# Short scans, a rearranged middle and a bank freed later: one change to a graph-attention and scan kernel

## The chip, the cores and the metric

The kernel runs on one Trainium2 chip, on all 8 NeuronCores, as one launch. Each core works on 2 of the 16 batches and never talks to the others. The metric is device microseconds of the slowest core, median of the runs. The engines are PE (TensorE), DVE (VectorE), ACT (ScalarE), POOL (GpSimd) and SP, which only issues loads and stores here.

## The reference, cut to what matters

Two residual layers act on `x` of shape 16 x 128 x 128. The first is a graph attention with 4 rounds over typed edges. The second, which the change touches, is a gated convolution with a clipped state recurrence:

```python
xr, gate = jnp.split(x @ W_in.T, 2, axis=-1)
xr = xr + t_emb[:, None, :]
xc = conv_general_dilated(xr, W_conv, ... 4 taps, causal, depthwise) + b_conv
xc = silu(xc)
xn = layernorm(xc) * ln_g + ln_b
Bm, Cm, dt = jnp.split(xn @ W_xproj.T, 3, axis=-1)
dt = jnp.tanh(dt @ W_dt.T + b_dt) * 0.01
Ad = 1.0 + dt * -jnp.tanh(A_log)
Bd = Bm * jnp.minimum(norm(xn), 1.0)

def step(h, inputs):                       # 16 states x 256 channels, 128 steps
    h = jnp.clip(h * ad[:, :, None] + bd[:, :, None] * xt[:, None, :], -10.0, 10.0)
    return h, jnp.einsum('bd,bdh->bh', ct, h)
y = ys + D * xn
return y * silu(gate) @ W_out.T
```

## The kernel before

Everything is kept in SBUF, and the order of each engine's work is written out by hand, with semaphores between the engines. A core has B = 2 batches. The attention is 8 slots (4 rounds x 2 batches). Then comes the middle: convolution, normalization and projections. Last are the scans.

**The scans.** The recurrence is divided by the running product of the decays, `inv`, so that a step becomes a clipped sum. 16 states x 256 channels of a batch are 32 groups of 128 rows; 4 groups are a unit, and there are 16 units, 8 per batch. `E` holds x times B for a unit (made by DVE for units 0, 9 and 10, by ACT for 5 to 7 and 12 to 15, by POOL for the rest). For a unit, PE's `upper(u)` takes the running sums of `E` with the triangle `TRI` into a PSUM bank, and adds the upper bound, which depends on time alone, from `Y3`. ACT copies the result to `HI`. PE's `lower(u)` then adds minus twice the bound to the bank. DVE's `scan(u)` runs `v = min(max(v, lower), upper)` along time (L996), one instruction over the 4 groups of 128 steps, 512 columns. POOL's `weigh(u)` multiplies by `CR` (L284; unit 15 on DVE), and PE's `collect(u)` sums over the states. So that the one instruction starts each of its four groups afresh, the first column of every group holds the exact first state, and a bound of 1e30 in row 64 of `Y3` resets the state there. The first states come from `first_inputs`, `first_inputs_everywhere` and `first_factors` on PE, `own_group` and `first_states` on DVE, `FIRST` on ACT, and the constants `GMASK` and `REPEYE`.

**Banks.** `scan_bank(u)` is bank (u + 2) mod 4. Banks 2 and 3 hold the convolutions of batches 0 and 1 before that, banks 0 and 1 the products of the gate. `upper(u)` waits until the bank is free:

```python
if u >= NBANKS:
    pe.wait_ge(s["v_ready"], u - NBANKS + 1)
elif u < B:
    pe.wait_ge(s["xs_ready"], u + 1)
else:
    pe.wait_ge(s["gate_ready"], u - B + 1)
```

`xs_ready` comes from `silu_product(b)` on DVE, `gate_ready` from `silu_gate(b)` (the second comes from batch 1 and frees bank 1, that of unit 3).

**The order around the change.** On PE: `convolve(0)`, `turn(7)`, `context(7)`, `turn_convolved(0)`, `gate(0)`, `project(0)`, `convolve(1)`, `turn_decay(0)`, `gate(1)`, `turn_products(0)`, four idle matmuls, `first_factors(0)`, and then the loop over units, with the work of the `side` table between them. In the loop `lower(u - 1)` stands behind `upper(u)`. On DVE the preparation of batch 1 (`projections`, `normed`, `step_times_a`, `decay`, `inverse_decay`, `products`, `input_weights`) stands between `scan(0)` and `scan(3)`. On ACT `upper(u)` (the copy to `HI`) alternates with the parts of `E` (`outer_states`), `keep_rows`, `step_size` and others. `causal(b)` makes `MT`, which `skip_part(b)` waits for on PE, together with `XD` from POOL's `skip(b)`. After unit 14 the tail is: scan, `weigh`, `collect`, `gate`, `project_out`, `result` and a store.

Of the kernel before, what the change touches and what calls it, by code (L numbers as in the profile page):

```python
# [17 lines left out]
ALU = mybir.AluOpType  # L18
# [38 lines left out]
RESET = 1e30  # L57
RESET_ROW = 64
# [26 lines left out]
def build_program(nc, xT, adj, w128, mask, rows, ind, bits, small, w16, out):  # L85
    with ExitStack() as ctx:  # L86
# [100 lines left out]
        GMASK = sb("GMASK", [P, NST])  # L187
        REPEYE = sb("REPEYE", [P, P])
        FIRST = sb("FIRST", [1, B, 2, P])
        XSEL = sb("XSEL", [P, B, OC, NST])  # L190
        UNEG = sb("UNEG", [P, B, NGRP])
        UCUT = sb("UCUT", [P, B, NGRP])
# [16 lines left out]
        def row(name, a=0, b=None):  # L209
# [19 lines left out]
            y3_blank repeye_ready first_rows_ready reset_ready gmask_ready xfirst_product xsel_ready xrep_product first_product uneg_ready ucut_ready start_ready  # L229
# [9 lines left out]
        CONV_BANK, PROJ_BANK = (2, 3), (6, 7)  # L239
        ONE, SIGNS = consts[0:1, 0:1], consts[0:1, 1:3]  # L240
# [3 lines left out]

        def first_columns(b):

            return HI[:, b * UPB:(b + 1) * UPB, :].rearrange("p u (g t) -> p (u g) t", t=S)[:, :, 0]
# [18 lines left out]
        def rest(b):  # L266

            return bank[4 + b][0:IROWS, 256:256 + S]

# [37 lines left out]
        def _(pe):  # L307
# [183 lines left out]
            def condition(b):  # L491

                mm(bank[CONV_BANK[b]][:, 0:DI], steps, TE[:, b, :], True, False)

            def convolve(b):

                pe.wait_ge(s["x1_ready"], b + 1)
                for k in range(TAPS):
                    x = mm(bank[CONV_BANK[b]][:, 0:DI], X1[:, b, k:k + S], WIN4[:, k, :], False, k == TAPS - 1)
                x.then_inc(s["conv_product"], 1)  # L500
# [33 lines left out]
            def upper(u):  # L534

                if u >= NBANKS:
                    pe.wait_ge(s["v_ready"], u - NBANKS + 1)
                elif u < B:
                    pe.wait_ge(s["xs_ready"], u + 1)
                else:  # L540
                    pe.wait_ge(s["gate_ready"], u - B + 1)
# [10 lines left out]
                if u == 0:  # L552
                    pe.wait_ge(s["reset_ready"], B + 1)
# [38 lines left out]
            def first_inputs(b):  # L592

                pe.wait_ge(s["xn_ready"], b + 1)
                for c in range(OC):
                    x = mm(bank[6 + b][:, 64 + c:65 + c], XN[0:1, b, c * P:(c + 1) * P], ONE)
                x.then_inc(s["xfirst_product"], 1)

            def first_inputs_everywhere(b):

                pe.wait_ge(s["xsel_ready"], b + 1)
                pe.wait_ge(s["repeye_ready"], 1)
                mm(bank[6 + b][:, 128:128 + NGRP], REPEYE[:],
                   XSEL[:, b].rearrange("p c g -> p (c g)")).then_inc(s["xrep_product"], 1)

            def first_factors(b):

                pe.wait_ge(s["first_rows_ready"], 2 * (b + 1))
                mm(bank[6 + b][:, 192:194], FIRST[:, b, 0, :], SIGNS)
                mm(bank[6 + b][:, 194:196], FIRST[:, b, 1, :], SIGNS).then_inc(s["first_product"], 1)  # L610

            def rows_of_bc(b):
                pe.wait_ge(s["ct_ready"], b + 1)
                pe.wait_ge(s["start_ready"], b + 1)
# [814 lines left out]
```

## Time and profile before

| what | value |
|---|---|
| median of 3 runs | 98.05 us (98.01 to 98.3) |
| the profiled execution's time | 98.27 us |
| its span, core 7 | 96.4 us |
| spans of the eight cores | 94.5 to 96.4 us |
| PE busy | 89.2 us (93% of the span) |
| DVE busy | 66.1 us (69%) |
| ACT busy | 39.9 us (41%) |
| POOL busy | 36.6 us (38%) |

The time of the execution is 1.9 us above the span of its slowest core. All times in the rows are counted from the start of core 7's span. Busy time of a matmul overlaps with that of the next, so starts say more than durations. Slices of the page, 2.4 us each, show PE and DVE together:

```profile
PE   5999997989999999999999999999999999999480
PEld 2447886868888879886876689876867897875240
DVE  4421479686869668695277687979997768565931
ACT  6003103342333433233344569995755667342000
POOL 3000100010690000000022079999799965596500
PEclk9999999999999999999999999999999999999965
```

### The profile page before, as it was taken

The page shows a single profiled execution, that of the slowest core. Times are in us where ns is not written, and L with a number is a line of the kernel's source. Part 1 is how long each engine was busy: PE and PEld are TensorE (multiplying, and loading weights), DVE is VectorE, ACT ScalarE, POOL GpSimd, SP SyncE. Part 2 cuts the span into 40 slices and gives each one's busy share as a digit, 9 for nine tenths or more (in the row PEclk, how much of TensorE's full clock was granted, in tenths as well). Part 3 has the DMA queues.
Part 4 walks back from the last instruction along what each step waited for, and adds up shares of the span by engine and source line. Part 5 has one row for each costly group of instructions (what it writes and reads, how often), then busy time and mean ns, then how long its engine had stood idle before and what let it go on. Part 6 is the DMA issues. An engine that isn't in the chain of part 4 may idle for free.

```text
span 96.4 us, 2002 instructions; the slowest of 8 cores (94.5 to 96.4 us)
## 1 busy us (share of the span) xinstructions
PE 89.2 (93%) x734; PEld 68.3 (71%) x734; DVE 66.1 (69%) x186; ACT 39.9 (41%) x124; POOL 36.6 (38%) x53
## 2 busy tenths in 40 slices
PE   5999997989999999999999999999999999999480
PEld 2447886868888879886876689876867897875240
DVE  4421479686869668695277687979997768565931
ACT  6003103342333433233344569995755667342000
POOL 3000100010690000000022079999799965596500
PEclk9999999999999999999999999999999999999965
DMA  2997289600000000000000000000000000000100
GB/s 50 190 228 226 42 231 332 169 2 3 0 0 0 7 0 3 0 0 7 0 0 0 0 0 0 0 3 7 0 0 3 0 7 0 0 0 0 34 0 27
DMA packets 2092, 3.79 MB, mean 39 GB/s; under 512 B 257, under 2 KB 1298, under 8 KB 2082
## 3 DMA queue, kind: packets, MB, share of 16 engines
q1 hardware_dynamic: 1648, 3.29, 12.6%
q10 hardware_dynamic: 434, 0.36, 1.9%
q8 instruction: 6, 0.10, 0.4%
q14 instruction: 4, 0.03, 0.1%
HBM read 3.52 MB, written 0.13 MB: 38 GB/s over the span
## 4 chain that ended last, share of the span: by engine, by line
PE 80%; DVE 12%; issue 3%; POOLq 1%; POOL 1%; ACT 0%; DVEq 0%
PE banks L309 77%; DVE ES L767 3%; POOLq L86 1%; DVE V L996 1%; PE banks L410 1%; DVE PP L695 1%; POOL root L1283 1%; DVE XC L695 1%; DVE ia L911 0%; DVE XN L695 0%; DVE st L864 0%; DVE XS L695 0%; DVE EL L695 0%; PE banks L523 0%; ACT TH L1073 0%
## 5 line engine op out<-in xcount | busy, mean ns | idle before, releaser
L996 DVE TENSOR_TENSOR_SCAN V<-banks,HI 128x512 f32<-128x512 f32 x16 | 19.4, 1215 | 5.9 <-PE banks L309 5.7
L284 POOL TENSOR_TENSOR HI<-V,CR 128x512 f32<-128x512 f32 x15 | 19.5, 1300 | 5.4 <-DVE V L996 5.3
L309 PE MATMUL banks<-TRI,E 128*128 128x128 f32 x128 | 17.8, 282 | 0.0
L309 PEld LDWEIGHTS banks<-TRI,E 128*128 128x128 f32 x128 | 15.7, 191 | 1.2 <-issue 0.8
L1073 ACT ACTIVATE HI<-banks 128x508 f32<-128x508 f32 x16 | 9.4, 589 | 10.3 <-PE banks L309 10.3
L309 PE MATMUL banks<-idle 128*128 128x512 bf16 x26 | 9.6, 509 | 1.0 <-DVE idle L697 1.0
L1073 ACT ACTIVATE E<-XN,BT 128x96 f32<-128x96 f32 (+1 forms) x32 | 10.0, 377 | 0.0
L309 PE MATMUL banks<-Y,BITS 128*128 128x512 bf16 x32 | 9.7, 379 | 0.3 <-DVE Y L695 0.2
L767 DVE TENSOR_REDUCE ES<-banks 128x128 f32<-128x512 f32 x8 | 5.5, 692 | 5.5 <-PE banks L309 5.4
L1283 POOL TENSOR_TENSOR root<-root_of,consts 128x1 f32<-128x1 f32 x2 | 1.1, 562 | 21.0 <-DVE root_of L692 21.0
L309 PE MATMUL banks<-XC,W 128*128 128x128 f32 x44 | 8.9, 285 | 0.0
L279 POOL TENSOR_TENSOR E<-XN,BT 128x512 f32<-128x512 f32 x6 | 6.4, 1075 | 2.9 <-DVE banks L695 2.9
L1073 ACT ACTIVATE PT<-banks 128x128 f32<-128x128 f32 x8 | 2.2, 276 | 11.8 <-PE banks L410 11.8
L309 PEld LDWEIGHTS banks<-XC,W 128*128 128x128 f32 x44 | 6.7, 191 | 0.2
L309 PE MATMUL banks<-HI,W 128*32 128x128 f32 x128 | 5.4, 287 | 1.3 <-POOL HI L284 1.3
L309 PEld LDWEIGHTS banks<-idle 128*128 128x128 bf16 x26 | 3.1, 134 | 4.6 <-issue 3.1
L309 PEld LDWEIGHTS banks<-HI,W 128*32 128x32 f32 x128 | 3.1, 110 | 3.6 <-POOL HI L284 1.8
L1073 ACT ACTIVATE VT<-banks,pvb,pv 128x128 f32<-128x128 f32 x8 | 3.6, 453 | 4.2 <-PE banks L309 4.2
L1073 ACT ACTIVATE EX<-EL,nmax 128x128 f32<-128x128 f32 x8 | 3.2, 402 | 3.5 <-DVE nmax L776 3.5
L309 PE MATMUL banks<-XT,W 128*128 128x128 f32 (+1 forms) x22 | 4.5, 284 | 0.0
L1073 ACT ACTIVATE U<-banks 128x128 f32<-128x128 f32 x8 | 2.2, 277 | 4.6 <-PE banks L309 4.6
L309 PE MATMUL banks<-PP,AREP 128*98 128x128 f32 x16 | 3.6, 308 | 0.5 <-DVE PP L695 0.5
(178 smaller groups left out, 175.0 us busy)
## 6 DMA issues: line engine op xcount, KB each, us to landing
ROWS<-rows SPq DMA_DIRECT2D x1, 912.0 KB, 6.5
W<-w SPq DMA_DIRECT2D x2, 256.0 KB, 4.4
W<-w SPq DMA_DIRECT2D x1, 512.0 KB, 7.6
W<-w SPq DMA_DIRECT2D x2, 192.0 KB, 5.9
W<-w SPq DMA_DIRECT2D x1, 320.0 KB, 6.8
W<-w SPq DMA_DIRECT2D x1, 288.0 KB, 3.5
XT<-xT ACTq DMA_DIRECT2D x1, 128.0 KB, 3.8
ADJ<-adj ACTq DMA_DIRECT2D x1, 128.0 KB, 4.8
```

The source lines that it names most:

```text
L86: with ExitStack() as ctx:
L279: return e.tensor_tensor(E[:, u, first * P:(first + groups) * P].rearrange("p (g n c) -> p g n c", n=NST, c=CG), x4, b4, ALU.mult)
L284: return e.tensor_tensor(HI[:, u, :].rearrange("p (g t) -> p g t", g=GU), V[:, u % NV, :].rearrange("p (g t) -> p g t", g=GU), CR[:, u // ...
L309: return nc.tensor.matmul(o, a, b, start=start, stop=stop, **k)
L410: nc.tensor.transpose(bank[U_BANK[n % B]][:, TP], PR[:, n, :], ident).then_inc(s["p_turned"], 1)
L695: return nc.vector.scalar_tensor_tensor(out=o, in0=a, scalar=sc, in1=b, op0=op0, op1=op1)
L767: nc.vector.tensor_reduce(ES[:, n, :], banks[:, 0:TYPES, cols(n % B)].rearrange("p k j -> p j k"), AX.X, ALU.max).then_inc(s["es_ready"], 1)
L996: nc.vector.tensor_tensor_scan(V[:, u % NV, :], scan_bank(u), HI[:, u, :], 0.0, ALU.max, ALU.min).then_inc(s["v_ready"], 1)
L1073: return nc.scalar.activation(o, i, f, bias=bias, scale=scale, **k)
L1283: tt(root[:, 0, b:b + 1], root_of[:, 0, b:b + 1], consts[:, 3:4], ALU.pow).then_inc(s["norm_root"], 1)
```

## The change

1. `scan(u)` is four instructions of 128 columns, each from a state of zero. The first states, the reset row and all that served them are gone, on all engines, and so are the four idle matmuls ahead of unit 0. `HI` is copied in full.
2. The convolution of batch b goes to the upper half of bank 4 + b, and `upper(0)` and `upper(1)` no longer wait for `xs_ready`. `condition(0)` stands before `values(7)` and waits for nothing; `turn_convolved(0)` stands before `context(7)`; `condition(1)` behind it.
3. `turn_decay(0)` stands between the third and the fourth tap of `convolve(1)`.
4. On DVE `silu_gate(0)` moves from before `step_times_a(0)` to behind `inverse_decay(0)`, `silu_gate(1)` from before `centre(1)` to behind `scan(1)`. `left_over(0)` and `all_parts(0)` move ahead of `growth(0)`, with the halves of `E` of unit 0 between them.
5. On ACT `first_part(0)` and `running_sums(0)` stand before `conv_tanh(1)`, `second_part(0)` before `gate_tanh(1)`.
6. On PE `lower(0)` stands before `upper(1)`, behind `turn_convolved(1)`. POOL's first `E` waits for the second half of DVE's.

```diff
-        CONV_BANK, PROJ_BANK = (2, 3), (6, 7)
+        PROJ_BANK = (6, 7)
+        def convolved(b):
+
+            return bank[4 + b][:, DI:2 * DI]
...
-                elif u < B:
-                    pe.wait_ge(s["xs_ready"], u + 1)
-                else:
+                elif u >= B:
                     pe.wait_ge(s["gate_ready"], u - B + 1)
...
+            condition(0)
             values(last)
-            pe.wait_ge(s["es_ready"], SLOTS)
-            condition(0)
             convolve(0)
             turn(last)
             kept_context(last)
+            turn_convolved(0)
+            context(last)
             condition(1)
-            context(last)
-            turn_convolved(0)
             gate(0)
             project(0)
-            convolve(1)
+            convolve(1, 0, 3)
             turn_decay(0)
-            first_inputs(0)
+            convolve(1, 3, TAPS)
+            turn_products(0)
             gate(1)
-            first_inputs_everywhere(0)
-            turn_products(0)
-            stay_warm(WARM[5], 2)
-            first_factors(0)
...
-            side = {0: lambda: turn_convolved(1), 1: lambda: (project(1), rows_of_bc(0)), 2: lambda: (weights_everywhere(0), linear_part(0), first_inputs(1)),
-                    3: lambda: (turn_decay(1), first_inputs_everywhere(1)), 4: lambda: turn_products(1), 5: lambda: (skip_part(0), add_linear(0)),
-                    6: lambda: first_factors(1), 7: lambda: (rows_of_bc(1), collects(0, 3)),
+            side = {0: lambda: (turn_convolved(1), lower(0)), 1: lambda: (project(1), rows_of_bc(0)), 2: lambda: (weights_everywhere(0), linear_part(0)),
+                    3: lambda: turn_decay(1), 4: lambda: turn_products(1), 5: lambda: (skip_part(0), add_linear(0)),
+                    7: lambda: (rows_of_bc(1), collects(0, 3)),
...
-                if u >= 1:
+                if u >= 2:
                     lower(u - 1)
...
-                if u % UPB == 0:
-                    v.wait_ge(s["start_ready"], u // UPB + 1)
-                nc.vector.tensor_tensor_scan(V[:, u % NV, :], scan_bank(u), HI[:, u, :], 0.0, ALU.max, ALU.min).then_inc(s["v_ready"], 1)
+                for g in range(GU):
+                    x = nc.vector.tensor_tensor_scan(V[:, u % NV, cols(g)], scan_bank(u)[:, cols(g)], HI[:, u, cols(g)], 0.0, ALU.max, ALU.min)
+                x.then_inc(s["v_ready"], 1)
...
-            silu_gate(0)
             step_times_a(0)
             decay(0)
             inverse_decay(0)
-            own_group(0)
+            silu_gate(0)
             products(0)
             silu_product(1)
             input_weights(0)
-            outer_dve(0)
+            outer_half(0)
+            left_over(0)
+            outer_half(1)
+            all_parts(0)
             growth(0)
-            left_over(0)
-            first_states(0)
-            all_parts(0)
             output_weights(0)
             spread(1)
             moments(1)
             variance(1)
-            silu_gate(1)
             centre(1)
             scan(0)
...
             scan(1)
-            own_group(1)
+            silu_gate(1)
             products(1)
...
             squares(0)
+            first_part(0)
+            running_sums(0)
             conv_tanh(1)
-            first_decays(0)
-            running_sums(0)
-            first_part(0)
-            first_inputs(0)
+            second_part(0)
             gate_tanh(1)
-            second_part(0)
             outer_states(0, 0, 4)
...
-            pool.wait_ge(s["rest_ready"], 1)
+            pool.wait_ge(s["e_dve_ready"], 2)
             outer_pool(1)
```

The order of instructions shows two places on which much rests. On PE, before, from `upper(2)` to `turn_decay(1)` (`TRI,E` are sums of a unit, `Y,BITS` its bounds, `BCR` the products for the weights and the linear part):

```order
L309 MATMUL banks<-TRI,E 128x128 [waits e_pool_ready,gate_ready]
L309 MATMUL banks<-TRI,E 128x128 x3
L309 MATMUL banks<-Y,BITS 128x512
L309 MATMUL banks<-Y,BITS 128x512 [waits hi_ready]
L309 MATMUL banks<-BCR,SMALL 128x128 [waits bc_kept]
L309 MATMUL banks<-BCR 128x128 [waits at_ready]
L309 MATMUL banks<-consts,XN 128x1 [waits xn_ready]
L309 MATMUL banks<-consts,XN 128x1
L309 MATMUL banks<-TRI,E 128x128 [waits e_pool_ready,gate_ready]
L309 MATMUL banks<-TRI,E 128x128 x3
L309 MATMUL banks<-Y,BITS 128x512
L309 MATMUL banks<-Y,BITS 128x512 [waits hi_ready]
```

And on PE in the changed kernel, from the products with `BCR` on:

```order
L300 MATMUL banks<-BCR,SMALL 128x128 [waits bc_kept]
L300 MATMUL banks<-BCR 128x128 [waits at_ready]
L300 MATMUL banks<-TRI,E 128x128 [waits e_pool_ready,gate_ready]
L300 MATMUL banks<-TRI,E 128x128 x3
L300 MATMUL banks<-Y,BITS 128x512
L300 MATMUL banks<-Y,BITS 128x512 [waits hi_ready]
L516 MATMUL banks<-IDENT,ia 48x128 [waits ia_ready]
```

Unit 3 still waits for the second `gate_ready` here; only the two small products with `XN` have gone from before it.

On DVE, before, from the end of batch 0's preparation to the second scan (`GATE` is `silu_gate(1)`):

```order
L692 TENSOR_SCALAR root_of<-mv 128x1 [waits moments_ready]
L695 SCALAR_TENSOR_TENSOR GATE<-GATE,banks 128x256 [waits gate_tanh]
L695 SCALAR_TENSOR_TENSOR CEN<-XS,mv,ROWS 128x256
L996 SCALAR_TENSOR_TENSOR V<-banks,HI 128x512 [waits start_ready,lo_product]
L695 SCALAR_TENSOR_TENSOR PRJ<-banks,root,PB 128x48 [waits affine_ready,proj_product,norm_root]
L695 SCALAR_TENSOR_TENSOR XN<-CEN,root,ROWS 128x256 [waits centred,norm_root]
L689 TENSOR_TENSOR tha<-th,nA 128x16 [waits na_ready,th_ready]
L692 TENSOR_SCALAR adec<-tha 128x16 [waits tha_ready]
L911 RECIPROCAL ia<-adec 128x48 [waits a_ready]
L996 SCALAR_TENSOR_TENSOR V<-banks,HI 128x512 [waits lo_product]
```

And on DVE in the changed kernel, from `tha` of batch 1 on:

```order
L653 TENSOR_TENSOR tha<-th,nA 128x16 [waits na_ready,th_ready]
L656 TENSOR_SCALAR adec<-tha 128x16 [waits tha_ready]
L865 RECIPROCAL ia<-adec 128x48 [waits a_ready]
L933 SCALAR_TENSOR_TENSOR V<-banks,HI 128x128 [waits lo_product]
L933 SCALAR_TENSOR_TENSOR V<-banks,HI 128x128 x3
L659 SCALAR_TENSOR_TENSOR GATE<-GATE,banks 128x256 [waits gate_tanh]
L872 SCALAR_TENSOR_TENSOR inv<-banks,zero 48x128 [waits zeroed,ia_turned]
L933 SCALAR_TENSOR_TENSOR V<-banks,HI 128x128 [waits lo_product]
L933 SCALAR_TENSOR_TENSOR V<-banks,HI 128x128 x3
```

`GATE` has moved from before the first scan of a unit to behind the second, past the whole of `tha`, `adec` and `ia`.

## Rows read from the trace of the kernel before

**Rows 1.** Cores: span and mean granted clock.

```profile
core 4: 94.5 us, clock 0.989
...
core 7: 96.4 us, clock 0.979
```

**Rows 2.** Chain of waits of core 7, in time: start us, us, what.

```profile
57.31 0.38 PE banks L309
...
67.18 4.51 PE banks L309 x32
...
72.17 16.53 PE banks L309 x184
...
88.73 1.24 DVE V L996
```

**Rows 3.** Groups by shape: count, busy us, mean ns, idle before.

```profile
L996 DVE TENSOR_TENSOR_SCAN V<-banks,HI 128x512 f32<-128x512 f32 x16 | 19.4, 1215 | 5.9 <-PE banks L309 5.7
...
L918 DVE TENSOR_TENSOR_SCAN inv<-banks,zero 48x128 f32<-48x128 f32 x2 | 0.8, 412 | 0.6 <-PE banks L523 0.6
```

**Rows 4.** DVE in time, 51 to 67: start us, us, instruction, idle before.

```profile
51.52 0.41 DVE L695 SCALAR_TENSOR_TENSOR GATE<-GATE,banks 128x256 f32<-128x256 f32 x1
...
52.27 0.45 DVE L911 RECIPROCAL ia<-adec 128x48 f32<-128x48 f32 x1
...
53.74 0.41 DVE L918 TENSOR_TENSOR_SCAN inv<-banks,zero 48x128 f32<-48x128 f32 x1
54.07 0.39 DVE L695 SCALAR_TENSOR_TENSOR XS<-TH,banks 128x256 f32<-128x256 f32 x1
54.58 0.17 DVE L689 TENSOR_TENSOR BT<-PRJ,banks 128x16 f32<-128x16 f32 x1
...
59.27 1.22 DVE L996 TENSOR_TENSOR_SCAN V<-banks,HI 128x512 f32<-128x512 f32 x1 [0.56 <-PE banks L309]
60.41 0.24 DVE L695 SCALAR_TENSOR_TENSOR PRJ<-banks,root,PB 128x48 f32<-128x48 f32 x1
...
61.11 0.26 DVE L689 TENSOR_TENSOR tha<-th,nA 128x16 f32<-128x16 f32 x1
...
61.98 1.16 DVE L996 TENSOR_TENSOR_SCAN V<-banks,HI 128x512 f32<-128x512 f32 x1
...
65.50 0.17 DVE L689 TENSOR_TENSOR BT<-PRJ,banks 128x16 f32<-128x16 f32 x1 [0.18 <-PE banks L529]
...
66.81 0.27 DVE L689 TENSOR_TENSOR MT<-banks,TRI 128x128 f32<-128x128 f32 x1
```

**Rows 5.** PE in time, 50 to 71.

```profile
50.21 0.65 PE L309 MATMUL banks<-WXC,XST 128*128 128x48 f32 x4
...
62.06 1.16 PE L309 MATMUL banks<-TRI,E 128*128 128x128 f32 x8
...
63.48 0.27 PE L523 MATMUL banks<-IDENT,ia 128*48 128x128 f32 x1
...
69.57 0.60 PE L309 MATMUL banks<-consts,FIRST 1*128 1x2 f32 x4
```

**Rows 6.** ACT in time, 52 to 61.

```profile
52.69 0.38 ACT L1073 ACTIVATE TH<-banks 128x256 f32<-128x256 f32 x1 [0.54 <-PE banks L309]
...
56.10 1.16 ACT L1073 ACTIVATE E<-XN,BT 128x96 f32<-128x96 f32 x4
57.72 0.59 ACT L1073 ACTIVATE HI<-banks 128x508 f32<-128x508 f32 x1 [0.47 <-PE banks L309]
...
60.68 0.21 ACT L1073 ACTIVATE th<-PRJ 128x16 f32<-128x16 f32 x1
```

**Rows 7.** POOL in time, 68 to 76.

```profile
68.36 1.27 POOL L284 TENSOR_TENSOR HI<-V,CR 128x512 f32<-128x512 f32 x1 [0.55 <-DVE V L996]
...
75.23 0.72 POOL L1278 TENSOR_TENSOR XD<-XQ,ROWS 128x256 f32<-128x256 f32 x1
```

**Rows 8.** PE by stretches, core 6, then core 7: length, busy, instructions, granted clock, DMA.

```profile
93.00:94.00 1.00, 0.17 (x2) 1.00 0.00 0
...
92.00:93.00 1.00, 0.90 (x10) 0.65 0.00 0
```

More of the change, by code:

```diff
@@ L186, in build_program @@
         Y3 = sb("Y3", [P, B, S], BF16)
[L187 to L192, printed above, removed]
         BT = sb("BT", [P, B, NST])
@@ L228, in build_program @@
             th_ready tha_ready a_ready ia_ready ia_turned inv_ready p1_ready rest_ready p2_ready y3_ready
-            y3_blank repeye_ready first_rows_ready reset_ready gmask_ready xfirst_product xsel_ready xrep_product first_product uneg_ready ucut_ready start_ready
+            y3_blank
             inv_turned at_ready bt_ready ct_ready bc_turned bc_kept mt_product mt_ready cr_product cr_ready xd_ready xq_ready
@@ L491, in condition, with convolve @@
             def condition(b):
[L493 to L500, printed above, removed]
+                mm(convolved(b), steps, TE[:, b, :], True, False)
+            def convolve(b, first=0, last=TAPS):
+                if first == 0:
+                    pe.wait_ge(s["x1_ready"], b + 1)
+                for k in range(first, last):
+                    x = mm(convolved(b), X1[:, b, k:k + S], WIN4[:, k, :], False, k == TAPS - 1)
+                if last == TAPS:
+                    x.then_inc(s["conv_product"], 1)
             def turn_convolved(b):
@@ L590, in skip_part @@
                     mm(y_half(b, c), XD[:, b, c * P:(c + 1) * P], ident, True, False)
[L592 to L610, printed above, removed]
             def rows_of_bc(b):
                 pe.wait_ge(s["ct_ready"], b + 1)
-                pe.wait_ge(s["start_ready"], b + 1)
                 nc.tensor.transpose(bank[6 + b][0:NST, 0:S], BT[:, b, :], ident)
@@ L848, in _ @@
                 row_maximum(n)
-                if n == 1:
-                    nc.vector.memset(bound_sel[RESET_ROW:RESET_ROW + 1, 1, :], 1.0).then_inc(s["reset_ready"], 1)
-                    v.wait_ge(s["y3_blank"], 1)
-                    for b in range(B):
-                        nc.vector.memset(Y3[RESET_ROW:RESET_ROW + 1, b, 0:1], RESET).then_inc(s["reset_ready"], 1)
                 if n in folds:
@@ L879, in silu_product @@
                 v.wait_ge(s["conv_tanh"], b + 1)
-                stt(XS[:, b, :], TH[:, b, :], 1.0, bank[CONV_BANK[b]][:, 0:DI], ALU.add, ALU.mult).then_inc(s["xs_ready"], 1)
+                stt(XS[:, b, :], TH[:, b, :], 1.0, convolved(b), ALU.add, ALU.mult).then_inc(s["xs_ready"], 1)
             def silu_gate(b):
@@ L967, in outer_dve @@
                 v.wait_ge(s["xn_ready"], u // UPB + 1)
-                if u == 0:
-                    for first in (0, GU // 2):
-                        outer(nc.vector, 0, first, GU // 2).then_inc(s["e_dve_ready"], 1)
-                else:
-                    outer(nc.vector, u).then_inc(s["e_dve_ready"], 1)
+                outer(nc.vector, u).then_inc(s["e_dve_ready"], 1)
             def causal(b):
@@ L1128, in conv_tanh @@
                 act.wait_ge(s["conv_product"], b + 1)
-                a_(TH[:, b, :], bank[CONV_BANK[b]][:, 0:DI], ACT.Tanh, scale=0.5).then_inc(s["conv_tanh"], 1)
+                a_(TH[:, b, :], convolved(b), ACT.Tanh, scale=0.5).then_inc(s["conv_tanh"], 1)
             def turned(b):
@@ L1171, in upper @@
                 act.wait_ge(s["hi_product"], u + 1)
-                a_(HI[:, u, :].rearrange("p (g t) -> p g t", t=S)[:, :, 1:],
-                   scan_bank(u).rearrange("p (g t) -> p g t", t=S)[:, :, 1:], ACT.Copy).then_inc(s["hi_ready"], 1)
+                a_(HI[:, u, :], scan_bank(u), ACT.Copy).then_inc(s["hi_ready"], 1)
             def outer_states(b, first, count):
@@ L1182, in outer_states @@
                     a_(o, x, ACT.Copy, scale=BT[:, b, n:n + 1]).then_inc(s["e_act_ready"], 1)
-            def first_decays(b):
-                act.wait_ge(s["ia_ready"], b + 1)
-                a_(FIRST[:, b, 1, :].rearrange("p (n c) -> p n c", c=CG), ia3[0:1, b, 0, :].rearrange("p (n o) -> p n o", o=1).broadcast_to((1, NST, CG)),
-                   ACT.Copy, scale=CLIP).then_inc(s["first_rows_ready"], 1)
-            def first_inputs(b):
-                act.wait_ge(s["cap_root"], b + 1)
-                act.wait_ge(s["bt_ready"], b + 1)
-                a_(FIRST[:, b, 0, :].rearrange("p (n c) -> p n c", c=CG), BT[0:1, b, :].rearrange("p (n o) -> p n o", o=1).broadcast_to((1, NST, CG)),
-                   ACT.Copy, scale=root[0:1, 1, b:b + 1]).then_inc(s["first_rows_ready"], 1)
             conv_tanh(0)
@@ L1228, in _ @@
             running_sums(1)
-            first_inputs(1)
             upper(5)
```

33 lines of the change are left out of this document (4 added, 29 removed).

## The prediction, made before the changed kernel was run

> **What bounds the kernel now.** I read the spans first: the eight cores differ by 1.9 us, and the slowest, core 7, starts its late stages later than the rest and ends at a mean granted clock of 0.979 [rows 1]. Every core's chain of waits has the same shape. From the first upper bound of the scans at 57.31 to 88.7 the chain is TensorE (PE) nearly without a break: the stretch that starts at 67.18, then 16.53 us from 72.17, then the scan of unit 14 and the tail [rows 2]. The only break is 0.2 us ahead of 67.18, where PE waits for `MT`. So in the last 40 us an edit counts if it moves PE's start, takes work from PE, makes PE wait, or lengthens the tail. VectorE (DVE) is nearly as full between 59 and 73: it is the engine that a longer scan hits.
>
> **The price of a split scan.** One scan of 512 columns takes 1215 ns; the one scan of 128 columns in the trace (48 partitions, also one PSUM and one SBUF operand) takes 412 ns [rows 3]. But DVE's next instruction starts 0.33 us after that scan's start (53.74 to 54.07), and 1.14 us after a long one's (59.27 to 60.41) [rows 4]. Four short ones thus hold DVE 4 x 0.33 = 1.32 us instead of 1.14, and end 3 x 0.33 + 0.41 = 1.40 us after their start instead of 1.22: **+0.18 us a unit** both ways. Bounds: nothing, if the overlap between like scans is perfect; 4 x 0.41 - 1.22 = +0.42, if they do not overlap. I take 0.18, since it comes from starts of the same form with real successors. The Trainium skill ("VectorE: DVE Perf Modes", the section on the trn2 errata) speaks against this edit: a fixed latency of about 150 cycles is paid per instruction, so tiles should have 512 elements or more. By its figure, an estimate, three more instructions cost 0.47 us a unit, more than my upper bound, and with five such scans on the path the sum below would grow by about 1.5 us.
>
> **The middle, as far as unit 0.** `condition(0)` no longer waits for `ES`, so the first convolution starts some 0.2 us sooner. That is lost at once: `turn_convolved(0)` now stands ahead of `context`, `condition(1)` and `gate(0)`, waits for `XS`, and holds all three up. `project(0)` starts at 50.2 as now [rows 5]. `silu_gate(0)` leaves DVE's path (0.33 us, 51.52 to 51.85), so `ia` starts at 51.95 instead of 52.27 and ends at 52.4. PE takes its turn after three taps, at 52.45, instead of 52.77; `own_group` is gone, and the running product starts at 52.8 instead of 53.74 [rows 4]: 0.95 us sooner. On ScalarE (ACT), though, `p` and `TRI` now stand ahead of the second `TH`. With `p` from 53.23, and 0.2 and 0.3 us for the two, `TH` starts at 53.7 instead of 52.69 [rows 6], `XS` of batch 1 at 54.1 (now 54.07) and `BT` at 54.45 (now 54.58). Of the 0.95 us, 0.1 is left there. After it come half of `E`, `left_over`, the other half and `Y3` (starts 54.7, 55.0, 55.2 and 55.6); the four instructions of the first states are not there any more. So PE's first upper bound starts at 56.2 instead of 57.31: 1.1 us sooner.
>
> **Unit 0's lower bound first.** It needs `HI` from ACT. There `p` (55.3), `TH` of the gate (55.5) and four parts of `E` (from 55.75; four take 1.16 us and hold ACT 1.06) come before it, so `HI` runs from 56.8 to 57.4 instead of from 57.72 [rows 6]. PE waits for it, and starts unit 1 at 57.65, against 57.74 now. The gain of PE is back to 0.1 us; what has gained is the first scan, at 57.85 instead of 59.27 [rows 4]. Unit 2 starts at 59.4, 0.25 us sooner.
>
> **The step that decides: who frees bank 1.** Before unit 3, `upper` waits for the second `gate_ready`, as bank 1 holds the gate's product of batch 1. Now `silu_gate(1)` gives it at 58.3, far ahead of PE's arrival at 62.06 [rows 5]. In the changed kernel it stands behind `scan(1)`. The way there: ACT's `th` of batch 1 follows `HI` of unit 1, `BCR` and two parts of `E` and starts at 60.4 (now 60.68 [rows 6]); `tha` at 60.6 instead of 61.11; from `tha` to the scan 0.87 us as now, so `scan(1)` at 61.5 instead of 61.98 [rows 4]. Then 1.32 for the four scans and 0.41 for the gate: free at 63.2. PE, which has lost `first_inputs(1)` and got here early, would be ready at 61.3. It **waits 1.9 us**, and unit 3 starts at 63.25 instead of 62.06: **+1.2 us**. Behind it in PE's queue are `lower(2)` and `turn_decay(1)`, at 64.7 instead of 63.48 [rows 5]. DVE's `products(1)` waits for that turn, and `scan(2)` is queued behind it, though its product will be ready. So `BT` of batch 1 starts at 66.65 (now 65.50), `MT` at 67.95 (now 66.81), and PE goes on with `skip_part(0)` at 68.35 instead of 67.18: +1.15.
>
> **From there to the end.** PE gets back 0.53 us from `first_factors(1)` (69.57 to 70.10) [rows 5] and 0.3 us from the wait for `start_ready` ahead of `rows_of_bc(1)`: +0.3. But GpSimd (POOL) has the other road. `weigh(3)` waits for `scan(3)`, which ends at 69.55, and starts at 69.7 instead of 68.36; from there POOL has no idle time until `skip(1)` at 75.23, so that ends at 77.3 instead of 75.96 [rows 7]. PE's `skip_part(1)`, now at 76.84, waits for it: **+0.5 us**, and PE is full from there until unit 14. In the tail the scans of units 14 and 15 follow each other, each longer by 0.18 and each waited for: +0.36. The sum without any change of clock is 0.5 + 0.36 = **+0.9 us**. Hidden: `REPEYE` on POOL and `GMASK` on DVE (early, off this stretch), `FIRST` on ACT, the 508 or 512 columns of `HI`. With the cover of the four idle matmuls gone, PE has three gaps instead of none: about 1.0 us before unit 0, 0.8 before its lower bound, and 1.9 before unit 3.
>
> **The clock.** On core 7 PE stood still for 1.29 us at 90.1 and worked lightly on either side; the granted clock was 0.65 on average between 92 and 93, so it fell from 2.4 to 1.2 GHz within that microsecond [rows 8]. The gap before unit 3 is longer than that one, and it comes with two others in the 7 us before. I take the clock to fall on at least one of the late cores. No row shows how long it stays low; at the lower level a microsecond of PE work takes two. Between unit 3's start and `skip_part(0)` lie 4.6 us of PE work with 0.5 us of slack, so the price is between nothing and 4.1 us. I take 2 us of work at the lower level, less the slack: +1.5.
>
> **Forecast.** +0.9 + 1.5 = +2.4 us on the profiled execution's 98.27, so 100.7; that execution is 0.2 above the median of 98.05, so I say **100.4 us**. Chance 0.47.
>
> **Rivals.**
> - *The wait, but no fall of the clock* on the core that ends last: +0.9, 98.95. For it: core 6 has the same chain, gap and all, 0.4 us earlier, and still had the full clock between 93 and 94 [rows 8]. Chance 0.27.
> - *The wait costs more*: short scans at the upper bound (+0.24 more each for scans 1, 2, 3, 14 and 15, +1.2), or a fall at an early gap as well: 101.6 to 103. Against it: the start of `XS` 0.33 us after the short scan's. Chance 0.10. The errata section named above leads here, to some 101.9.
> - *The gate comes in time* (the other side). If `silu_gate(1)` ends by 61.3, PE starts unit 3 at 61.25 (-0.8), is held only by `MT` (at 66.1, -0.7) and by POOL's `skip(1)` (75.6), and comes to `skip_part(1)` 1.2 sooner; with the tail's 0.36 the time is 0.85 lower: 97.2. It needs ACT and DVE, from the running product on, to be 1.9 us ahead of my walk. Between the two the end follows unit 3's start one for one, so the sign turns where that start is 62.35. My steps are sums of starts that the trace shows, so an error of 0.9 us is unlikely. Chance 0.08.
> - *No measurable change*: an error of that size, or short scans for nothing and no fall of the clock: 98.05. Chance 0.08.
>
> A measurement here can tell about 0.3% (0.3 us) from no change. Faster 0.08, same 0.08, slower 0.84 (0.47 + 0.27 + 0.10). The range has to leave out no more than 2 in 10: from 98.6, below the case without a fall, to 101.7, with the first part of the costlier case.
>
> **What would show it.** In the changed profile: unit 3's first `TRI` product 1 to 2 us after the product of `BCR`, released by the `GATE` of DVE; idle time of DVE ahead of the second `inv` above 1 us; short scans of about 0.41 us that start 0.33 apart; the first upper bound 1.1 us sooner but unit 1 at its old place; a granted clock below 1 after about 63. If unit 3 follows the `BCR` product at once, the walk through ACT is wrong, and with it the sign.

## The result: 100.41 us, 2.4% slower

The changed kernel takes 100.41 us (median of 4 runs, 99.87 to 100.88), the kernel before 98.03 us beside it: a ratio of 1.0238, with a 95% interval of 1.0155 to 1.0321. One of the four executions, of 100.88 us, was in a slower state of the chip, and the ratio leaves it out. The profiled execution took 100.27 us, with a span of 98.3 us, where the one before had 98.27 and 96.4. The cores come first, as span and mean granted clock:

```profile
core 0: 96.6 us, clock 0.993
...
core 2: 97.0 us, clock 0.960
core 3: 98.3 us, clock 0.961
core 4: 96.5 us, clock 0.992
```

The answer to [rows 1] is that there are now two kinds of core: 0, 1, 4 and 6 near 0.99, and 2, 3, 5 and 7 at 0.96. Core 3, the slowest, is one of the second kind. Its PE in time, from the first projection to `skip_part(1)` (start us, us, instruction, idle before and its releaser):

```profile
49.24 0.54 PE L300 MATMUL banks<-WXC,XST 128*128 128x48 f32 x4
...
54.16 1.21 PE L300 MATMUL banks<-TRI,E 128*128 128x128 f32 x8 [1.11 <-DVE E L270]
55.21 0.38 PE L300 MATMUL banks<-Y,BITS 128*128 128x512 bf16 x1
...
56.45 0.39 PE L300 MATMUL banks<-Y,BITS 128*128 128x512 bf16 x1 [0.64 <-ACT HI L1008]
56.67 1.05 PE L300 MATMUL banks<-TRI,E 128*128 128x128 f32 x8
...
58.37 1.06 PE L300 MATMUL banks<-TRI,E 128*128 128x128 f32 x8
...
60.12 0.38 PE L300 MATMUL banks<-BCR 16*128 16x128 f32 x2
62.30 1.22 PE L300 MATMUL banks<-TRI,E 128*128 128x128 f32 x8 [1.79 <-DVE GATE L659]
...
64.38 1.92 PE L300 MATMUL banks<-TRI,E 128*128 128x128 f32 x8
...
69.17 0.68 PE L300 MATMUL banks<-IDENT,XD 128*128 128x128 f32 x4 [0.52 <-issue]
...
78.14 0.71 PE L300 MATMUL banks<-IDENT,XD 128*128 128x128 f32 x4 [0.15 <-POOL XD L1192]
```

These rows stand against [rows 5]. PE meets three gaps, 1.11, 0.64 and 1.79 us, and the third, ahead of unit 3, ends when DVE gives the gate's product. The eight `TRI` products of unit 4 then take 1.92 us where others take 1.05 to 1.06: TensorE is at its lower level. DVE over the same stretch, for [rows 4]:

```profile
55.99 1.07 DVE L659 SCALAR_TENSOR_TENSOR CEN<-XS,mv,ROWS 128x256 f32<-128x256 f32 x1
56.98 1.35 DVE L933 TENSOR_TENSOR_SCAN V<-banks,HI 128x128 f32<-128x128 f32 x4
...
58.60 1.21 DVE L659 SCALAR_TENSOR_TENSOR XN<-CEN,root,ROWS 128x256 f32<-128x256 f32 x1
59.73 0.26 DVE L653 TENSOR_TENSOR tha<-th,nA 128x16 f32<-128x16 f32 x1
...
60.62 1.30 DVE L933 TENSOR_TENSOR_SCAN V<-banks,HI 128x128 f32<-128x128 f32 x4
61.84 0.40 DVE L659 SCALAR_TENSOR_TENSOR GATE<-GATE,banks 128x256 f32<-128x256 f32 x1
64.62 0.41 DVE L872 TENSOR_TENSOR_SCAN inv<-banks,zero 48x128 f32<-48x128 f32 x1 [2.38 <-PE banks L516]
```

`GATE` runs from 61.84, behind the four scans of unit 1, and unit 3 starts 0.06 us after it ends. Behind it DVE itself stands idle for 2.38 us, since what it needs next is queued behind PE's wait.

The clock is read from PE by stretches (length, busy and count, granted clock, DMA). On core 3:

```profile
61.00:62.00 1.00, 0.00 (x0) 1.00 0.00 0
62.00:63.00 1.00, 0.70 (x6) 1.00 0.00 0
63.00:64.00 1.00, 1.00 (x7) 0.63 0.00 0
64.00:65.00 1.00, 1.00 (x5) 0.50 0.00 0
65.00:66.00 1.00, 1.00 (x7) 0.50 0.03 8
66.00:67.00 1.00, 1.00 (x5) 0.67 0.00 0
```

and on core 0, across the same gap:

```profile
62.00:63.00 1.00, 0.18 (x1) 1.00 0.00 0
63.00:64.00 1.00, 1.00 (x9) 1.00 0.00 0
```

On core 3 the clock is at 0.5, the lower of its two levels (1.2 GHz), for some 3.4 us right behind the wait, and then back at 2.4; on core 0 it doesn't move. How many cores fall differs between executions: in the one of 100.54 us seven of the eight have a mean clock of 0.959 to 0.966. The same work takes more time on the one than on the other, and nothing else differs: counted from the start of `project(0)` the eight cores agree within 0.02 us as far as unit 3.

So the time is best told in moments counted from `project(0)` on each core, in us. Each column is the start of a group of PE's rows: the `TRI` products of a unit, the two `IDENT,XD` turns; the last is the end of DVE's last `OUT`.

| | unit 0 | unit 1 | unit 2 | unit 3 | `skip_part(0)` | `skip_part(1)` | last `OUT` |
|---|---|---|---|---|---|---|---|
| before | 5.77 | 7.53 | 9.45 | 11.85 | 16.97 | 26.63 | 43.69 (core 7 44.21) |
| after, cores 0, 1, 4, 6 | 4.92 | 7.43 | 9.14 | 13.06 | 18.32 | 27.30 | 44.90 |
| after, core 3 | 4.92 | 7.43 | 9.14 | 13.06 | 19.93 | 28.90 | 47.04 |

The other three cores whose clock fell end at 46.53, 46.44 and 46.03. `project(0)` itself starts at 48.5 to 49.9 us of a core's span, and before at 48.8 to 50.2: that is the order in which the cores come to their data, and which core happens to be late in one execution moves a span by some tenths.

### The profile page after: what moved, and what is told of

Read it like the earlier page. It is cut to its first block, busy times and chain, and to the rows that moved or that the text cites. A ratio compares the mean times of both kernels' runs of the same rounds, so it can differ in the third digit from the quotient of the medians.

```text
span 98.3 us, 1975 instructions; the slowest of 8 cores (96.4 to 98.3 us)
## 1 busy us (share of the span) xinstructions
PE 86.9 (88%) x710; PEld 66.1 (67%) x710; DVE 69.0 (70%) x222; ACT 38.6 (39%) x120; POOL 36.3 (37%) x52
## 4 chain that ended last, share of the span: by engine, by line
PE 63%; DVE 17%; issue 8%; POOL 6%; ACT 3%; DVEq 0%; POOLq 0%
PE banks L300 62%; DVE V L933 7%; POOL HI L275 3%; DVE XN L659 2%; DVE banks L659 2%; ACT E L1008 1%; POOL XQ L1186 1%; PE banks L401 1%; POOL XD L1192 1%; DVE HI L275 1%; DVE ES L731 1%; DVE Z L659 1%; ACT TH L1008 1%; POOL root L1197 1%; PE banks L516 1%
## 5 line engine op out<-in xcount | busy, mean ns | idle before, releaser
L933 DVE TENSOR_TENSOR_SCAN V<-banks,HI 128x128 f32<-128x128 f32 x64 | 21.4, 398 | 3.3 <-PE banks L300 3.3
L300 PE MATMUL banks<-TRI,E 128*128 128x128 f32 x128 | 18.6, 291 | 2.9 <-DVE GATE L659 1.8
L300 PEld LDWEIGHTS banks<-TRI,E 128*128 128x128 f32 x128 | 16.8, 201 | 4.8 <-issue 2.3
L1008 ACT ACTIVATE HI<-banks 128x512 f32<-128x512 f32 x16 | 9.5, 594 | 13.4 <-PE banks L300 13.1
L300 PE MATMUL banks<-Y,BITS 128*128 128x512 bf16 x32 | 10.6, 407 | 0.8 <-ACT HI L1008 0.6
L300 PE MATMUL banks<-idle 128*128 128x512 bf16 x22 | 7.7, 486 | 1.0 <-DVE idle L661 1.0
```

What stands on the lines that cost most here:

```text
L300: return nc.tensor.matmul(o, a, b, start=start, stop=stop, **k)
L933: x = nc.vector.tensor_tensor_scan(V[:, u % NV, cols(g)], scan_bank(u)[:, cols(g)], HI[:, u, cols(g)], 0.0, ALU.max, ALU.min)
L1008: return nc.scalar.activation(o, i, f, bias=bias, scale=scale, **k)
```

## The experiments

Ten kernels ran, in three jobs with their own runs of the kernel before (98.08, 97.96 and 98.15 us). The first theory was the prediction's: the order of the gate makes a wait of PE, the wait makes the clock fall, and the short scans are the smaller part. Its rival was that the short scans, or the removed first states, carry the loss.

**The gate's place, in the changed kernel.** `silu_gate(1)` goes back ahead of `centre(1)`.

```
             variance(1)
+            silu_gate(1)
             centre(1)
...
             scan(1)
-            silu_gate(1)
             products(1)
```

> The changed kernel with silu_gate(1) on VectorE back ahead of centre(1) (bank 1 free early). Theory (TensorE's wait of 1.8 us for the second gate ahead of unit 3 is the core of the loss, and the fall of the clock follows from that gap): the wait is gone, unit 3 starts 1.5 to 2 us sooner, no core falls below full clock before the tail, and the time is 97.2 to 97.8, below the kernel before (98.0). Rival A (the 48 additional scan instructions cost the time): still above 99.5. Rival B (the four idle matmuls that are missing ahead of unit 0 cost the time, by the clock): 99 to 100, with a clock below 1 on some cores between 55 and 62.

97.65 us, 0.9963 of before (0.9931 to 0.9995). In PE's rows of core 6, whose `project(0)` starts at 51.39:

```profile
62.59 1.16 PE L300 MATMUL banks<-TRI,E 128*128 128x128 f32 x8
...
76.94 0.71 PE L300 MATMUL banks<-IDENT,XD 128*128 128x128 f32 x4 [0.99 <-POOL XD L1192]
```

Unit 3 starts at 11.19 from `project(0)`, with no wait ahead of it, and the clock stays up until the tail on every core, though the gaps of 1.11 and 0.64 us and the short scans are still there. This one line in another place is worth 2.76 us (100.41 against 97.65; by the two intervals it can be 0.9 more or less), more than the whole loss. Neither the short scans nor the first states that are gone carry the loss, as both are here as in the changed kernel. The last row shows the next bound: PE waits 0.99 us for `skip(1)` on POOL, so that `skip_part(1)` comes at 25.53, where 24.5 would be free to it.

**The gate's place, in the kernel before.** The same line moved the other way, and nothing else.

```
-            silu_gate(1)
             centre(1)
...
             scan(1)
+            silu_gate(1)
             own_group(1)
```

> The kernel before with nothing but silu_gate(1) moved behind scan(1) on VectorE. Theory: the gate ends near 63.4 instead of 58.3, unit 3 starts near 63.5 instead of 62.06, the first states of batch 1 come 1.2 later, and the time is 1.2 us higher (99.2), or up to 100.4 if the clock falls on a late core. Rival A and rival B: this move costs nothing that can be measured, 98.0 to 98.3.

100.95 us, 1.0277 (1.0238 to 1.0316): above the range. Unit 3 came at 13.27, 1.42 us later, and `skip_part(0)` at 19.7 to 20.2. The size was missed on the clock's side: it fell on all eight cores behind a wait of 1.35 us, the only gap of PE above 0.3 us in this kernel's middle.

**The scans alone.** The kernel before, with only the scan split in four.

```
-                nc.vector.tensor_tensor_scan(V[:, u % NV, :], scan_bank(u), HI[:, u, :], 0.0, ALU.max, ALU.min).then_inc(s["v_ready"], 1)
+                for g in range(GU):
+                    x = nc.vector.tensor_tensor_scan(V[:, u % NV, cols(g)], scan_bank(u)[:, cols(g)], HI[:, u, cols(g)], 0.0, ALU.max, ALU.min)
+                x.then_inc(s["v_ready"], 1)
```

> The kernel before with nothing but each scan split into four of 128 columns. Theory (0.18 us for each scan): six scans stand ahead of the first states of batch 1, which rows_of_bc(1) waits for, so TensorE loses 0.6 to 1.1 us by unit 8, and the tail 0.36: 99.0 to 99.5. If the overlap between like scans is perfect: 98.0. Rival A, with the upper price of 0.42: 3.4 us, 101.4. Mean of one short scan about 0.41 us, starts 0.33 apart.

99.22 us, 1.0107 (1.0065 to 1.0149), inside the range. DVE of its core 4, of one unit and what follows it:

```profile
71.21 1.35 DVE L997 TENSOR_TENSOR_SCAN V<-banks,HI 128x128 f32<-128x128 f32 x4
72.48 0.99 DVE L279 TENSOR_TENSOR E<-XN,BT 128x512 f32<-128x512 f32 x1
```

Four short scans hold DVE for 1.27 us and end 1.35 us after their start; the long one does it in 1.14 and 1.22 [rows 4]. So **0.13 us a unit**, where 0.18 was taken. Unit 3 stays at 11.85; `skip_part(0)` comes 0.15 later, `skip_part(1)` 0.37, the last `OUT` 0.80. The time is 1.14 us above that of the kernel before, more than this 0.80: on cores 0, 1 and 6 the clock falls before the last `OUT`, which ends at 44.86 to 45.22 instead of 44.50. Alone, then, the split costs nearly half of what the whole change costs. In the changed kernel other parts of the change pay for it, as `e1_gate_early`, with the same short scans, isn't slower than the kernel before.

**The wait without the fall.** In the changed kernel PE gets idle matmuls for most of its wait, behind the first scan so that they can't run sooner. They write to bank 2, which the first scan has left free.

```
                     side[u]()
+                if u == 2:
+                    pe.wait_ge(s["v_ready"], 1)
+                    stay_warm(8, 2)
```

> The changed kernel with 8 idle matmuls of 512 columns (1.7 us) on TensorE between linear_part(0) and unit 3, in bank 2, where it stands still otherwise; the wait for the gate stays. Theory (0.9 us of the loss is the wait and the scans, 1.2 to 1.5 the fall of the clock behind the gap): every core keeps full clock until the tail, the time is 98.9 to 99.4. Rival A: no change, 100.4. Rival B (the gaps ahead of unit 0 matter): the clock still falls on some cores before 62, 100 or more.

98.53 us, 1.0065 (1.0032 to 1.0099). On its core 4:

```profile
60.93 1.90 PE L300 MATMUL banks<-idle 128*128 128x512 bf16 x8
```

Unit 3 comes at 13.05 and `skip_part(0)` at 18.32, as in the changed kernel, and no core's clock falls before its tail; the last `OUT` ends at 44.9 to 45.2. The same delays without the fall are 1.88 us cheaper than the changed kernel, so the fall costs about that much of its 2.38 (by the two intervals 0.9 more or less). The time came out 0.4 below the range. Part of that is the core that is late: here `project(0)` starts at 49.73 us at the latest, and in the profiled execution of before at 50.21.

**The constants that went.** The prediction had called `GMASK` hidden and not counted the three memsets. This kernel is the changed one with them put back, with zeros written where zeros stand and nothing reading `GMASK`; nothing else is computed.

```
+                if n == 1:
+                    nc.vector.memset(bound_sel[64:65, 1, :], 0.0).then_inc(s["reset_ready"], 1)
+                    v.wait_ge(s["y3_blank"], 1)
+                    for b in range(B):
+                        nc.vector.memset(Y3[64:65, b, 0:1], 0.0).then_inc(s["reset_ready"], 1)
...
                     gained_weights()
+                    v.wait_ge(s["bits_loaded"], 16)
+                    nc.vector.tensor_reduce(GMASK[:], ident_bf.rearrange("p (g c) -> p g c", c=CG), AX.X, ALU.add).then_inc(s["gmask_ready"], 1)
```

> The changed kernel with four small instructions of VectorE back in the attention loop: the memset of a bound's row and two of Y3 in slot 1 (here of zeros), and the reduce to GMASK in slot 3, whose result nothing reads. Theory (they stand in the chain of waits ahead of PP, so their removal, which the prediction called hidden, is a gain of its own): the loop from the first to the last R,L product of TensorE takes 28.95 us as before the change, instead of 28.50, and the time is 0.45 us higher than the changed kernel's (100.4), about 100.8. Rival (the loop got shorter by the other edits of the last slot): the loop stays at 28.50 and the time at 100.4.

101.2 us, 1.0325 (1.0282 to 1.0368), against 1.0238 for the changed kernel. In the second slot of the attention loop DVE of the changed kernel (core 4) goes, from the row maximum `nmax` to `PP`, which PE waits for next,

```profile
20.32 0.29 DVE L740 TENSOR_REDUCE nmax<-EL 128x1 f32<-128x128 f32 x1
20.67 0.35 DVE L659 SCALAR_TENSOR_TENSOR PP<-banks,W,PL 128x128 f32<-128x128 f32 x1
```

and with the memsets back (core 0)

```profile
20.06 0.29 DVE L741 TENSOR_REDUCE nmax<-EL 128x1 f32<-128x128 f32 x1
20.42 0.11 DVE L811 MEMSET BITS<- 1x64 uint32 x1
20.48 0.07 DVE L814 MEMSET Y<- 1x1 bf16 x2
20.61 0.35 DVE L660 SCALAR_TENSOR_TENSOR PP<-banks,W,PL 128x128 f32<-128x128 f32 x1
```

From `nmax` to `PP` are 0.35 us, and 0.55 with them. The whole loop, from the first `R`, `L` product on PE to the last, takes 28.95 us before, 28.50 in the changed kernel and 28.88 here: 0.38 of the 0.45 us comes back. The memsets' slot has 0.20 of it, the slot with `GMASK` 0.19 (4.25 us from one `R`, `L` product to the next before and here, 4.06 in the changed kernel). The time itself, 0.8 us above the changed kernel's, doesn't show this, as the two intervals overlap: the clock fell on all eight cores, on core 0 twice. The chain of waits of the kernel before (core 7) had all four instructions on it:

```profile
21.06 0.17 DVE BITS L850
21.23 0.02 DVE Y L853 x2
...
29.71 0.19 DVE GMASK L828
```

**What bounds the repaired kernel.** The next four stand on `e1_gate_early`. First POOL's `skip(1)` ahead of `weigh(6)`:

```
             reorder(1, 1)
-            weigh(6)
             skip(1)
+            weigh(6)
```

> The kernel with the gate early (e1), and on GpSimd skip(1) ahead of weigh(6). Theory (with the gate in time the kernel is bound by GpSimd, for whose XD of batch 1 TensorE waits 0.98 us): XD is ready 1.2 us sooner, the wait is gone, and the time is 0.8 to 1.0 us below e1's 97.65, 96.7 to 96.9. Rival (VectorE with its short scans is the bound): no change, 97.5 to 97.7.

96.78 us, 0.9864 (0.9815 to 0.9913): as expected. `skip_part(1)` comes at 24.38 instead of 25.53, and PE has no gap there.

Then the middle: `conv_tanh(1)` on ACT ahead of `first_part(0)` and `running_sums(0)`, and the last context and `condition(1)` on PE ahead of `turn_convolved(0)`.

```
             context(last)
             condition(1)
+            turn_convolved(0)
             gate(0)
...
             squares(0)
+            conv_tanh(1)
             first_part(0)
             running_sums(0)
-            conv_tanh(1)
```

> e6, and conv_tanh(1) on ScalarE ahead of first_part(0) and running_sums(0), and context(7) and condition(1) on TensorE ahead of turn_convolved(0) again. Theory (two of the moves of the changed kernel cost time where they stand: XS of batch 1 waits 0.5 us for ScalarE, project(0) stands 0.2 us later than before the change): project(0) starts 6.2 us after the last R,L product instead of 6.45, XS of batch 1 comes 0.7 sooner, unit 0 0.5 to 0.7 sooner, and the time is 0.4 to 0.7 below e6's. Rival (GpSimd, full from the second half of E on, or VectorE sets the end whatever the middle does): less than 0.2 below e6.

96.48 us, 0.9853 (0.9816 to 0.9891). Half of the theory fell. Unit 0 comes at 4.52 instead of 4.92, so ACT's half is worth 0.40 of unit 0's start; the time is 0.30 below `e6_skip_sooner`, which the intervals don't tell from nothing. PE's half is worth next to nothing: from the last `R`, `L` product to `project(0)` are 6.42 us, against 6.45 in the changed kernel and 6.23 before. So the turn ahead of the context isn't what makes `project(0)` late. What is left is `condition(1)`. It now shares bank 5 with the last slot's turn, so it has to come behind ACT's copy of that turn. Before, PE ran it at 48.40 to 49.03, partly beside DVE's `XS` (48.37 to 48.79, core 7). In the changed kernel it runs at 48.07 to 48.69, all of it behind `XS`, which ends at 47.42 (core 3), with the gate's products and `project(0)` queued behind it. The rows point at it; no run moved it alone. On core 0 of `e7_middle_order` `MT` came 1.1 us late, which no other core shows: the `p`, `W`, `inv` product ahead of it took 1.47 us there and 0.35 on core 1, since it waited for an instruction of POOL (the last section has the rows).

Third, `lower(0)` behind `upper(1)` again, from `e1_gate_early`, to see what its place in the change is worth:

```
-            side = {0: lambda: (turn_convolved(1), lower(0)), 1: ...
+            side = {0: lambda: turn_convolved(1), 1: ...
...
                 upper(u)
-                if u >= 2:
+                if u >= 1:
                     lower(u - 1)
```

> e1 with lower(0) on TensorE behind upper(1) again, as before the change. Theory (putting unit 0's lower bound first moves the first scan, not TensorE's end, and with the gate early GpSimd sets the end): the first scan starts 0.3 to 0.6 us later, unit 1 up to 0.7 us sooner, the time stays within 0.3 us of e1's 97.65. Rival (the lower bound first is what gained in e1): 0.5 us or more above e1, 98.2.

97.14 us, 0.9925 (0.9884 to 0.9966): 0.51 below `e1_gate_early`, more than the expected 0.3, though the two intervals overlap. The first scan starts later, 8.19 for 7.74, and yet unit 1 starts at 6.57 instead of 7.43, since PE doesn't wait for `HI`, and the rest of PE is 0.55 sooner as far as unit 3. POOL takes most of that away: `skip_part(1)` is at 25.43 for 25.53.

With both, POOL's swap and the new middle, the place of `lower(0)` should count for more:

> e7 with lower(0) on TensorE behind upper(1) again. Theory (the lower bound first holds TensorE up by 0.6 to 0.9 us for HI of unit 0; where VectorE and GpSimd set the end of this stretch nothing is gained by its removal but fewer gaps): units 1 and 2 start 0.5 to 0.9 us sooner, and the time is within 0.4 us of e7's 96.48, rather below. Rival (the first scan decides): 0.4 or more above e7.

The edit is that of `e8_lower_behind`, made in `e7_middle_order`. **95.67 us, 0.9791 (0.9745 to 0.9838)**: 2.5 us faster than the kernel before, 4.7 faster than the changed one, and the expectation missed on the good side. Its PE on core 2:

```profile
54.23 1.21 PE L300 MATMUL banks<-TRI,E 128*128 128x128 f32 x8 [0.61 <-DVE E L270]
```

One gap of 0.61 us is left of the three. `skip_part(1)` is at 23.76 and the last `OUT` ends at 41.25 on all eight cores.

Last, how early the gate has to be: in the changed kernel, `silu_gate(1)` directly behind `normed(1)`.

```
             normed(1)
+            silu_gate(1)
             step_times_a(1)
...
             scan(1)
-            silu_gate(1)
```

> The changed kernel with silu_gate(1) behind normed(1) instead of behind scan(1), that is after the first scan and 1.9 us sooner than in the changed kernel, 4 us later than in e1. Theory (what matters of its place is only whether it ends before TensorE reaches unit 3, at 11.1 us after project(0)): it ends at about 10.9 to 11.2, unit 3 starts at 11.2 to 11.3 instead of 13.05, no core's clock falls ahead of the tail, and the time is within 0.4 us of e1's 97.65. Rival (any place behind the first scan costs, by VectorE's load): 98.5 or more.

97.27 us, 0.9928 (0.9891 to 0.9966). DVE on its core 3, where `project(0)` starts at 49.86:

```profile
60.35 0.41 DVE L659 SCALAR_TENSOR_TENSOR GATE<-GATE,banks 128x256 f32<-128x256 f32 x1
```

It starts 10.49 from `project(0)`, is over at 10.90, and unit 3 starts at 11.19 as in `e1_gate_early`. So the gate has 0.3 us to spare here and is 1.8 us too late behind the scan. It had to be at least 1.8 us sooner, and the scan alone holds DVE for 1.2 of that (60.62 to 61.84). Directly ahead of that scan, behind `inverse_decay(1)`, it would end at 11.8, an estimate from DVE's rows of the changed kernel (60.62 less 49.24, and 0.4), which is 0.6 too late; that place wasn't run.

## Why the prediction was right, and where it was off

The sign, the place and the size of the whole held: 100.4 forecast, 100.41 measured. That the two agree to 0.01 us is luck: without the fall of the clock the sum was +0.9 and `e4_idle_matmuls` has +0.45, and the fall was put at 1.5 and is 1.88, two errors of opposite sign. The steps, each against its moment from `project(0)` (core 7 of before, which the prediction walked along, starts it at 50.21):

- **The first bounds.** The upper bound of unit 0 was put 1.1 us sooner, at 56.2, which is 5.99; it starts at 5.97. Unit 1, foreseen at 7.44, starts at 7.43, unit 2 at 9.14 for 9.19, the first scan at 7.74 for 7.64. ACT's detour held PE for 0.64 us, where 0.8 was foreseen, and `e8_lower_behind` shows what it takes: 0.86 us of unit 1.
- **Bank 1.** The walk gave the gate's end at 63.2, or 12.99; measured 13.00 (62.24 less 49.24). Unit 3 was put at 13.04 and came at 13.06, with 1.79 us of waiting for 1.9. `e1_gate_early` removes the wait and the loss, `e3_gate_late_in_before` makes both without the rest of the change, and `e10_gate_behind_normed` shows that the gate may stand behind the first scan as long as it ends before PE arrives. This cause is shown from both sides.
- **The clock.** Foreseen as a fall on at least one core that counts, at +1.5 us. It fell on four of eight cores, which end 1.13 to 2.14 us behind the others, and `e4_idle_matmuls` puts the fall at 1.88 us of the program's time. Its price was near the middle of the bounds (nothing to 4.1). The fall at an early gap, a part of the costlier rival, shows on no core of the changed kernel's profile and on one of `e5_constants_back`: core 0, from 55.1 on, behind the gap that ends at 54.66.
- **The short scans.** 0.18 us a unit was taken; 0.13 was measured alone. Alone it costs the kernel before 1.14 us, a part of it by the clock in the tail. The Trainium skill ("VectorE: DVE Perf Modes", "The TRN2 errata") would make it 0.47, by the estimate of the prediction; the measurement decides, and the tail followed it with 0.14 a scan. Beside the other engines the four take between 1.30 and 1.37 us to their end.
- **The step that failed: "`project(0)` starts at 50.2 as now", with `GMASK` "hidden".** It was two errors that nearly cancel. The memsets and `GMASK` stood on the path of the attention loop, and their going gives 0.45 us, of which `e5_constants_back` brings 0.38 back. The chain of waits of the kernel before had them both. The prediction read this chain from 57.31 on, called `GMASK` early and off its stretch, and counted no memset. Against the gain `project(0)` comes 0.22 us later behind the last `R`, `L` product (6.45 for 6.23); the first convolution starts 0.07 sooner (0.2 foreseen) and `XS` comes 0.18 sooner, but the turn and what stands around it lose more. `e7_middle_order` shows that the order of the turn and the context isn't it; the rows point at `condition(1)`, and this stays untested.
- **POOL's road and the tail, mis-sized.** `skip_part(0)` was put 1.15 later and came 1.35 later, `skip_part(1)` 0.67 for 0.5, the end 1.21 for 0.9. Part of the first is DVE waiting for POOL: the `p`, `W`, `inv` product of `left_over(1)` takes 1.24 us (core 3) where it took 0.92, ahead of `MT`; in `e1_gate_early`, where it doesn't wait, it takes 0.34. Of the 1.21, the two scans of the tail have 0.28 where 0.36 was counted (from `scan(14)` to the end of the last `OUT` are 5.45 us, and 5.17 before, on core 4 of both), and 0.26 are lost between `skip_part(1)` and `scan(14)`, where nothing was counted; what takes them stays open.

Of the rivals, the wait without a fall is what cores 0, 1, 4 and 6 did; had it been so on all cores, the time would have been that of `e4_idle_matmuls`, 98.53, and the rival had said 98.95. The other side, the gate in time at 97.2, is `e1_gate_early` with 97.65: the mechanism was right, with POOL's 0.99 us of wait giving back a part. Another part goes in the tail: on six of its eight cores the clock falls before the last `OUT`, and the way there from `skip_part(1)` takes 17.9 to 18.4 us, against 17.6 on cores 3 and 6. The costlier case had short scans at 0.42 a unit; they took 0.13. What the prediction didn't see at all is that the change holds a gain. With `silu_gate(1)`, `lower(0)`, `conv_tanh(1)` and the turn of batch 0 back in their old places, and POOL's `skip(1)` moved, which was no part of the change, the time is 95.67.

## What to carry to other kernels

When work is reordered, list for every bank or buffer who frees it, and walk the freeing engine's new queue up to that instruction; the price of one line behind a scan was here 2.8 us, and it arose on another engine. Price a wait of TensorE twice, once as time and once as the clock that may fall behind it, and if it can't be removed, fill it with products into a free bank. When a change has several parts and the sum is a loss, put back one part at a time before the whole is judged, and read the chain from the first instruction, as small constants set up early can stand on the path of a loop.

## What the runs showed of the hardware

**The same gap doesn't always cost the clock.** Eight cores met the same three gaps within 0.02 us of each other, and four kept 2.4 GHz. In `e3_gate_late_in_before`, with a single wait of 1.35 us, all eight fell; in the changed kernel with the constants back, all eight, one of them a second time ahead. PE's rows up to the fall don't tell the two kinds of core apart. The Trainium skill ("TensorE: Matmul & The Clock Gate", "What's actually happening") says that what the clock gate goes by isn't reset when a kernel starts, and that for this reason the place where the clock changes varies from run to run; cores of one execution that differ are in agreement with it, though no run here sets that phase. The low level lasted some 3.4 us on core 3 and the core then had its full clock back.

**Some instructions of DVE wait until one of POOL has ended.** POOL in the changed kernel, core 3, over the stretch of the DVE rows above:

```profile
54.69 2.10 POOL L270 TENSOR_TENSOR E<-XN,BT 128x512 f32<-128x512 f32 x2 [2.64 <-DVE E L270]
...
57.44 2.09 POOL L270 TENSOR_TENSOR E<-XN,BT 128x512 f32<-128x512 f32 x2
```

`CEN` (the centred `XS`) and `XN` (the normalized one) take 1.07 and 1.21 us here. By itself `CEN` takes 0.48, as at 58.23 on core 7 of the kernel before.

The ends tell what happens. POOL's `E` end at 56.78 and 59.53, and `CEN` and `XN` end 0.28 us behind them, at 57.06 and 59.81. The `p`, `W`, `inv` product ends at 68.88, 0.15 us behind a part of `E` that ends at 68.73. On all cores of all twelve kernels these three kinds of instruction took longer than by themselves (0.48, 0.48 and 0.35 us) 223 times, and each time they ended 0.28 us (`CEN`, `XN`) or 0.15 us (the product) behind the end of an instruction of POOL. So they don't run slower: they wait until POOL's instruction is over. Either can be the one that waits. The product and POOL's `weigh` in `e7_middle_order`, on core 0 and then on core 1:

```profile
64.19 1.47 DVE L659 SCALAR_TENSOR_TENSOR banks<-p,W,inv 48x128 f32<-48x128 bf16 x1
64.25 1.26 POOL L275 TENSOR_TENSOR HI<-V,CR 128x512 f32<-128x512 f32 x1
...
64.31 0.35 DVE L659 SCALAR_TENSOR_TENSOR banks<-p,W,inv 48x128 f32<-48x128 bf16 x1
64.37 1.41 POOL L275 TENSOR_TENSOR HI<-V,CR 128x512 f32<-128x512 f32 x1
```

The product starts 0.06 us ahead of `weigh` on both. On core 0 it waits for `weigh`, on core 1 it goes ahead and `weigh` takes 0.15 us more. What decides between them, and what the two engines share, isn't shown. For `XN` of the changed kernel the wait cost little: ACT's `th` ends at 59.59, and `tha`, which needs it, starts at 59.73, as `XN` ends, so `XN` held it up for 0.14 us at most. For the product it counted, as `MT` and `skip_part(0)` stand behind it.

**A short instruction's own time and its spacing differ.** Grouped by shape, the 64 short scans of the changed kernel read

```profile
L933 DVE TENSOR_TENSOR_SCAN V<-banks,HI 128x128 f32<-128x128 f32 x64 | 21.4, 398 | 3.3 <-PE banks L300 3.3
```

398 ns of one, but four end 1.30 to 1.37 us after the first starts, not 1.59: neighbours overlap, and the sum of means would have given 0.37 us a unit for the split instead of 0.13.
